# A selective-scan kernel: VectorE multiplies two blocks by C in one 128x1024 instruction instead of two 128x512 ones

### Which function is being tuned?

```python
DIM, L, Bsz, D_IN, DS = 256, 4096, 2, 512, 16
def step(h, inp):                      # one of L steps
    xt, dtt, Bt, Ct = inp
    dA = jnp.exp(dtt[:, :, None] * A)
    h = h * dA + (dtt * xt)[:, :, None] * Bt[:, None, :]
    return (h, jnp.einsum('bds,bs->bd', h, Ct))
...
m1 = _mamba(_layernorm(x1), ...)       # x1: the permuted sequence
m2 = _mamba(_layernorm(x2), ...)       # x2: x1 flipped
out = einsum(conv_w, concat(despiral(m1), despiral_r(m2))) + conv_b
```

### What does the change do?

VectorE's two multiplications by C of blocks 0 and 1 become one instruction over two neighbouring PSUM banks, with the row of C broadcast over the two blocks. The single instruction waits until both scans are done and then raises the semaphore `hc_vector` by 2 at once. The two scans before it, block 2's multiplication and all other engines are as they were.

```diff
+        def times_c_both(g):
+
+            dve.wait_ge(c_ld[g % C_RING], 16 * (g // C_RING + 1))
+            dve.wait_ge(scanned, BLOCKS * g + KH)
+            rows_c = c_bc[g % C_RING][:, 0:T].unsqueeze(1).to_broadcast([P, KH, T])
+            nc.vector.tensor_tensor(hb[g % RING][:, 0:KH], da_ps[:, 0:KH], rows_c, ALU.mult).then_inc(hc_vector, KH)
+
         def times_c(g, b):
             dve.wait_ge(c_ld[g % C_RING], 16 * (g // C_RING + 1))
             dve.wait_ge(scanned, BLOCKS * g + b + 1)
...
                 scan(g, 0)
                 scan(g, 1)
-                times_c(g, 0)
-                times_c(g, 1)
+                times_c_both(g)
```

### What does the profiler show before the change?

The page is one execution under the profiler, slowest core; times in us unless marked ns, Lnnn a source line. Parts: engine busy times, 40 slices in busy tenths (PEclk is TensorE's granted clock), DMA queues, the critical chain, the costliest instruction groups (busy, mean ns, idle before and its releaser), DMA issues.

```text
span 1926.8 us, 25032 instructions; the slowest of 8 cores (1903.1 to 1926.8 us)
## 1 busy us (share of the span) xinstructions
PE 1389.0 (72%) x7554; PEld 956.7 (50%) x7554; DVE 1708.4 (89%) x1891; ACT 1454.5 (75%) x3194; POOL 1733.8 (90%) x671
## 2 busy tenths in 40 slices
PE   1667786857768685867878787777878787776666
PEld 1234555545455454545555455545555454445445
DVE  0059999999999999989999999999999999999984
ACT  3367788787877878787877788787887888787753
POOL 0068999999999999999999999999999999999994
PEclk9978896977878797887869797887879888887788
DMA  9868999898988989989887888888888888897552
GB/s 256 284 171 251 261 253 254 241 260 251 250 246 248 242 247 251 266 235 250 247 253 234 243 264 250 252 249 256 236 254 240 260 245 266 249 257 222 171 166 86
DMA packets 149888, 463.22 MB, mean 240 GB/s; under 512 B 19920, under 2 KB 41680, under 8 KB 149744
## 3 DMA queue, kind: packets, MB, share of 16 engines
q1 hardware_dynamic: 141072, 444.59, 80.6%
q0 software_dynamic: 5120, 10.52, 1.8%
q10 hardware_dynamic: 3552, 6.42, 0.9%
HBM read 434.20 MB, written 27.26 MB: 240 GB/s over the span
## 4 chain that ended last, share of the span: by engine, by line
POOL 44%; DMA 31%; issue 13%; DVE 4%; PE 4%; ACT 3%; SPq 1%; POOLq 0%; DVEq 0%; ACTq 0%
POOL arena L1268 31%; DMA arena<-bc_scr 29%; POOL arena L1199 8%; POOL arena L1208 2%; DVE da_ps L1335 2%; DVE arena L1341 1%; DMA arena<-spiral_dram 1%; SPq L588 1%; PE g_ps L786 1%; POOL arena L1245 1%; ACT da_ps L1133 1%; PE g_ps L792 1%; POOL arena L1217 1%; PE g_ps L776 1%; DMA arena<-x_tok_dram,rows 0%
## 5 line engine op out<-in xcount | busy, mean ns | idle before, releaser
L1268 POOL TENSOR_TENSOR arena<-arena 128x2048 f32<-128x2048 f32 x256 | 1160.3, 4533 | 43.4 <-issue 40.6
L1335 DVE TENSOR_TENSOR_SCAN da_ps<-da_ps,arena 128x512 f32<-128x512 f32 x708 | 882.5, 1280 | 64.4 <-ACT da_ps L1133 45.8
L810 PE MATMUL y_ps<-arena 128*128 128x128 f32 x4096 | 641.4, 320 | 251.6 <-POOL arena L1199 251.5
L810 PEld LDWEIGHTS y_ps<-arena 128*128 128x128 f32 x4096 | 572.6, 167 | 376.4 <-POOL arena L1199 281.2
L1133 ACT ACTIVATE da_ps<-arena 128x512 f32<-128x512 f32 x1024 | 686.7, 686 | 17.6 <-ACT arena L915 0.5
L1341 DVE TENSOR_TENSOR arena<-da_ps,arena 128x512 f32<-128x512 f32 x708 | 457.5, 678 | 11.4 <-DMA arena<-bc_scr 11.3
L1335 DVE TENSOR_TENSOR_SCAN arena<-da_ps,arena 128x512 f32<-128x512 f32 x316 | 395.4, 1268 | 5.2 <-ACT da_ps L1133 5.1
L1199 POOL TENSOR_TENSOR arena<-arena 128x512 f32<-128x512 f32 (+1 forms) x256 | 389.8, 1523 | 4.2 <-ACT arena L1000 4.2
L786 PE MATMUL g_ps<-arena 128*128 128x512 f32 x512 | 238.4, 610 | 12.6 <-ACT arena L925 11.8
L1000 ACT ACTIVATE arena<-da_ps 128x2 f32<-128x2 f32 (+1 forms) x452 | 76.0, 168 | 197.6 <-DVE arena L1341 193.5
L977 ACT ACTIVATE arena<-arena 128x1024 f32<-128x1024 f32 x192 | 200.8, 1046 | 0.4 <-issue 0.4
(11 more groups left out here) (97 smaller groups left out, 1057.0 us busy)
## 6 DMA issues: line engine op xcount, KB each, us to landing
arena<-bc_scr SPq DMA_DIRECT2D x512, 512.0 KB, 6.3
arena<-spiral_dram SPq DMA_DIRECT2D x216, 512.0 KB, 9.7
arena<-despiral_dram SPq DMA_DIRECT2D x64, 512.0 KB, 7.0
y_scr<-arena SPq DMA_DIRECT2D x32, 512.0 KB, 9.4
xt_scr<-arena ACTq DMA_DIRECT2D x8, 512.0 KB, 8.5
xn_scr<-arena SPq DMA_DIRECT2D x32, 128.0 KB, 9.8
arena<-xt_scr SPq DMA_DIRECT2D x8, 512.0 KB, 8.3
arena<-in_proj_dram SPq DMA_DIRECT2D x2, 512.0 KB, 16.3
```

Of the source, the lines that this page charges most:

```text
L810: m = nc.tensor.matmul(sums_at(q, b % KH), hb[g % RING][:, b, q * P:(q + 1) * P], ident, is_transpose=True, start=False, stop=last, skip_g ...
L1268: nc.gpsimd.tensor_tensor(hb[g % RING].rearrange("p (s k) t -> p s k t", s=2), both, rows_b, ALU.mult).then_inc(bu_ready, 1)
L1335: nc.vector.tensor_tensor_scan(h, da_ps[:, b], hb[g % RING][:, b], where[:, st, k:k + 1], ALU.mult, ALU.add).then_inc(scanned, 1)
```

### How fast was the old version?

| | |
|---|---|
| time, median of 3 runs | 1921.01 us (1918.73 to 1925.46) |
| profiled execution | 1928.66 us, span of its slowest core 1926.8 us |
| VectorE (DVE) busy | 1708.4 us, 89% of the span |
| GpSimd (POOL) busy | 1733.8 us, 90% |
| ScalarE (ACT) busy | 1454.5 us, 75% |
| TensorE (PE) busy | 1389.0 us, 72% |
| from 200 to 1800 us | VectorE busy 1532.11 of 1600 us, GpSimd 1546.94 of 1600 us |
| multiplications by C on VectorE | 708 of 128x512, 457.5 us in all |

### What did the forecast say?

VectorE and GpSimd together were taken as the bound. A wait of 0.125 us less a saved start of 0.06 us gave about 0.065 us a step, 17 us over 256; a third, some 6 us, counted: 1927 us, range 1914 to 1938.

### Did it help?

Slower: a run takes 0.69% more time than it did.

| | before | after |
|---|---|---|
| median time | 1923.49 us (1918.73 to 1927.8, 6 runs) | 1937.41 us (1935.24 to 1943.67, 6 runs) |
| profiled execution, span of its slowest core | 1926.8 us | 1936.2 us |
| VectorE busy / GpSimd busy | 1708.4 / 1733.8 us | 1714.9 / 1734.1 us |
| multiplications by C on VectorE | 708 of 128x512, 457.5 us | 256 of 128x1024, 314.0 us, and 196 of 128x512, 131.0 us |

The changed kernel takes 1.0069 times the time of before (95% interval 1.0041 to 1.0098), 13.9 us more. In the changed source the merged multiplication is L1343, and block 2's is L1348.

What follows compares the result with a forecast made beforehand.

Steps and rivals of the forecast that it cites:

- The added wait: VectorE, before the merged multiplication: it needs the second scan finished, costing 0.125 us a step (overlap 0.09 plus 0.034 us).
- The lost overlap: VectorE: block 0's multiplication starts at 603.07 while the second scan runs to 603.16; merging loses these 0.09 us a step.
- The start saved: VectorE: merging two multiplications removes one instruction start in each of 256 steps, saving 0.06 us a step.
- The net: VectorE takes about 0.065 us more in a step, 17 us over 256 steps.
- The share that reaches the end: A third of VectorE's added time, some 6 us, lengthens the kernel; waits for exponentials and GpSimd's own waits absorb part.
- That VectorE and GpSimd bound the kernel together: In the 1600 us of the middle, VectorE and GpSimd are each busy for about 96% of the time.
- That no other engine is touched by the joint release: No other engine gains, since ScalarE's save waits for both multiplications already.
- The way to a faster time: Larger start saving without extra wait, or faster streaming: 0.1 us a step saved, half on the path, about 1908 us.

### Why was the prediction right on the direction and too small in the size?

**The main cause.** The merged multiplication reads what the scan just ahead of it on VectorE wrote, and has to wait for that scan. Before, block 0's multiplication needed only the scan before that one, and it ran on with no gap. With the two old instructions kept and only that wait moved to the second scan, VectorE's step went from 6.50 to 6.72 us and the kernel took 1948.94 us against 1933.38, a ratio of 1.0084 (1.0052 to 1.0117). That is as much as the change's own 1.0069 (1.0041 to 1.0098), 13.9 us; the two intervals overlap.

**The added wait, said to cost 0.125 us a step: right in kind, mis-sized.** This is the step that failed. The term had two parts. The lost overlap of 0.09 us was read rightly. The other 0.034 us was taken from the only other place where VectorE waits for its own last instruction, the aggregate behind the statistics, and there the gap is still 0.034 us after the change. Behind a scan it is larger: 0.10 us with 128x512 multiplications and 0.14 us with the merged one. In all the wait put off the start by 0.20 us and by 0.23 us a step, and that is what the runs show in place of 0.125 us.

**The start saved, said to be worth 0.06 us: about right.** The size was an estimate that no row of the kernel before gave. In place the merged instruction takes the engine for 1.14 us instead of 1.18, so 0.04 us; two instructions with the same wait took 1.20 us. With a scan put between, where nothing waits, the step was 6.44 us merged and 6.51 us with two instructions, 0.07 us. The shown duration was 1.226 us for an expected 1.21.

**The net, said to be 0.065 us a step and 17 us over 256 steps: 0.18 us and 46 us.** The step went from 6.50 to 6.68 us. Over the whole run VectorE's busy time rose by 6.5 us (1708.4 to 1714.9) and the gaps before the merged instruction came to 34.7 us, 41 us together. The error lies nearly all in the wait.

**The share that reaches the end, said to be a third: right in size, half right in its reason.** 13.9 of 46 us is 30%. The run with the wait alone gives 15.6 us for 0.22 x 256 = 56 us, 28%. The third was a guess that no sum stood behind, so its fit is in part luck. The reason named ScalarE's exponentials and GpSimd's own waits as what absorbs the rest. On the slowest core VectorE's idle time before its scans fell from 69.6 to 46.1 us: that for the exponentials from 50.9 to 40.5 us, and that for GpSimd, which the prediction did not name, from 17.5 to 5.2 us. That for the DMA of C fell from 11.3 to 5.7 us; together 29 us. GpSimd's own waits absorbed nothing: the idle time before its largest multiplication (L1268) grew from 43.4 to 54.2 us, and it grew on every one of the eight cores.

**That VectorE and GpSimd bound the kernel together: right by their busy time, not by the chain of the core that sets the time.** Before the change VectorE was only 4% of the chain that ended last there, with GpSimd at 44% and DMA at 31%; after it VectorE was 19%. That fits a core on which part of the added time is free until VectorE becomes the later one; no run was made to test it. The other cores paid more: with the wait alone moved, the fastest core of an execution took 24.9 us longer (1907.5 to 1932.4 us, means over 17 and 5 executions) and the slowest 15.9 us (1932.1 to 1948.0 us). The measured time is that of the slowest core, and the share of 30% holds for it.

**That no other engine is touched by the joint release: right.** With only the release of block 0 put off to that of block 1, the kernel took 1933.38 us, the same as before (0.9981 to 1.002).

**The way to a faster time**, a wait that costs nothing beyond the lost overlap and a start saved of more than 0.06 us, did not come about: in place the wait cost 0.23 us and the start gave 0.04 us.

So the forecast of 1927 us with a range of 1914 to 1938 held the 1937.41 us only at its edge, 0.6 us inside: a third of an added 46 us, not of 17. Of the 10.4 us between forecast and measurement, 2.5 us come from the base, which was 1921.01 us in three runs and 1923.49 us in six. Had the wait been sized at 0.23 us, the same sum would have read 256 x (0.23 - 0.06) / 3, or 15 us.

The Trainium skill, "VectorE: DVE Perf Modes", section "Rules for kernel authors", says of chained VectorE operations: "Don't try to fuse for perf — DRAIN happens regardless. Minimize op *count*, not sems". The change fuses two operations and lowers the count. In place the trace agrees with the first half, as the fusing did not pay, and goes against the second: 256 instructions fewer and a step 0.18 us longer. With the scan of block 2 put ahead of the multiplications the trace agrees with it: the step was 6.44 us merged and 6.51 us with two instructions.

Where an instruction reads what the one just ahead on VectorE wrote, the section "The DRAIN you can't avoid" of that page names a semaphore, or one VectorE instruction in between, as what keeps it from reading old values. Every kernel here kept its semaphore waits, so no run here shows such a read. What the runs show is what such a wait costs in time: with the scan of block 2 in between, the gap of 0.14 us was gone and the multiplication again started 0.09 us ahead of the scan's shown end.

### What carries over to other kernels?

Merging two instructions moves the first one's dependence to the later of its producers. If that is the instruction just ahead on the same engine, price the lost overlap and the gap by itself (here 0.20 to 0.23 us) against the start that is saved (here 0.04 to 0.07 us). An instruction put between removes the gap, but look at who waits for the result. Here putting off the release of two banks by one scan cost about as much as the gap had: the merged kernel took 1.0071 times the time of before with the scan between and 1.0069 times without it.

### What did the runs show of the hardware?

- The gap when VectorE waits for its own last instruction was not the same everywhere: 0.034 us behind the 128x256 statistics (1.1 us over 32), 0.10 us behind a 128x512 scan with a 128x512 multiplication waiting, 0.14 us with the 128x1024 one. The runs don't show what makes these differ.
- A 128x1024 multiplication from two PSUM banks with a broadcast row took 1.206 us where nothing waits for the instruction ahead, and 1.226 us in place; two of 128x512 one after the other show as 1.27 us. No penalty of crossing from one bank to the next is to be seen.
- The profile gives most of this gap no releaser. Of 40.4 us of idle time before the merged instruction 5.7 us were put down to the DMA of C and only 2.0 us to the scan; the start times in the timeline show the rest.
- The order of VectorE's instructions mattered: the same instructions with one scan moved ahead of two multiplications took 1.3% longer (ratio 1.0132, 1.0068 to 1.0197). ScalarE's wait for those multiplications rose from 193.5 to 338.5 us over the whole run, and VectorE's wait for exponentials before its scans into PSUM from 45.8 to 79.2 us.
